# First-layer weights of the single half tiles: read from fixed buffers that are filled on chip

## What was changed

The high parts of the first-layer weights of each single half tile, [128, 2048] bf16, are copied from the weights in SBUF to one of eight buffers in SBUF (`WS`), at addresses known when the program is built. SyncE issues four copies in the first full tiles, four before the last full tile's load, and the ninth among the singles, into the first buffer. `single_hidden` reads the high parts there (four of its six matmuls per step) and the low parts from the weights as before. The buffers lie in the part of `region` that the scatter used earlier; `region` grows by 256 columns, and the block of zeros for TensorE's idle matmuls becomes a view of `zero`.

```diff
@@ -50,6 +50,7 @@
 SHARED = N_TOK // TILE
 ROW = 2 * D + 4
 N_SC = 6
+N_WS = 8
 ZERO = -(-POSITIONS * ROW // 2 // TILES)
 ADDS = 2 * FULL + SINGLE
 HEAD = 11
@@ -59,7 +60,7 @@
 ALL_W = (EXPERTS + 1) * EW
 W_CHUNKS = TILES
 CHUNK = ALL_W // W_CHUNKS
-REGION = 14592
+REGION = 14848
 SCRATCH = 8192
 NEG = -0.5
 EPS = 1e-5
@@ -124,11 +125,11 @@
         expert_f = sb("expert_f", [P, SLOT_TILES], F32)
         warm = sb("warm", [P, 1], F32)
         expert_i = sb("expert_i", [P, SLOT_TILES], I32)
+        idle = zero[:, 0:D // 2].bitcast(HALF)
         ident = const[:, C_ID:C_ID + P]
         mask = const[:, C_MASK:C_MASK + CW]
 
 
-        idle = sb("idle", [P, D], HALF)
         region = sb("region", [P, REGION], F32)
         at = {"A": 0, "B": 0}
 
@@ -197,7 +198,9 @@
                 .rearrange("p (t n) -> p t n", t=GROUP) for i in range(N_SC)]
         sc = [region[:, sc_at + i * GROUP * ROW // 2:sc_at + (i + 1) * GROUP * ROW // 2].bitcast(HALF)
               .rearrange("p (t n) -> p t n", t=GROUP) for i in range(N_SC)]
-        assert sc_at + N_SC * GROUP * ROW // 2 <= REGION
+        WS = [region[:, sc_at + i * KC * FF // 2:sc_at + (i + 1) * KC * FF // 2].bitcast(HALF)
+              for i in range(N_WS)]
+        assert sc_at + N_SC * GROUP * ROW // 2 <= REGION and sc_at + N_WS * KC * FF // 2 <= REGION
         assert r_at >= sc_at + GROUP * ROW
 
         bank = [ctx.enter_context(nc.psum_tensor(f"bank{i}", [P, 512], F32)) for i in range(8)]
@@ -238,6 +241,7 @@
             sem("s_r"), sem("s_hot"), sem("s_rank"), sem("s_below"), sem("s_pow"), sem("s_slots"), sem("s_experts"))
 
         ld_mark, ld_XS = sems("ld_mark", 2), sems("ld_XS", 4)
+        ld_WS = sems("ld_WS", N_WS)
         ld_XT, ld_b2, ld_res, st_y = sems("ld_XT", 2), sems("ld_b2", 2), sems("ld_res", 2), sems("st_y", 2)
         ld_sc, st_sc = sems("ld_sc", N_SC), sems("st_sc", N_SC)
         st_add, ld_acc, st_own, st_out = sem("st_add"), sems("ld_acc", HEAD), sems("st_own", 2), sem("st_out")
@@ -387,6 +391,7 @@
                     sp.dma_start(one(res_v, t - 4), x2[k % 4]).then_inc(st_res[k % 4], 16)
                 if live(t, 0):
                     if isinstance(t, int) and t == 0:
+                        sp.wait_ge(s_idle, 1)
                         sp.wait_ge(s_zero, 1)
                         sp.dma_start(res_d[N_TOK:N_TOK + 2 * P].rearrange("(h p) n -> p h n", p=P),
                                      zero[:, 0:2 * D].rearrange("p (h n) -> p h n", h=2)).then_inc(st_zero, 16)
@@ -433,6 +438,14 @@
 
                 sp.wait_ge(s_h, 8 * (HEAD + FULL + (q - 3 if q >= 4 else q % 2 - 1)))
                 sp.dma_start_transpose(XS[q % 4], single_rows[q]).then_inc(ld_XS[q % 4], 16)
+
+            def load_first_weights(q):
+
+                n = FULL + q
+                if q >= N_WS:
+                    sp.wait_ge(s_h, 8 * (HEAD + n - N_WS + 1))
+                e = sp.value_load(expert_i[0:1, n:n + 1], min_val=0, max_val=EXPERTS - 1)
+                sp.dma_start(WS[q % N_WS], W[:, bass.ds(sp.snap(e * EW), KC * FF)]).then_inc(ld_WS[q % N_WS], 16)
 
             def load_single_mark(n, p):
 
@@ -526,10 +539,14 @@
             for n in range(2, 4):
                 load_slot(n, (HEAD + n) % 2)
                 load_b2(HEAD + n, n)
+                for q in range(2 * (n - 2), 2 * (n - 1)):
+                    load_first_weights(q)
             with loop(sp, 4, FULL - 1, 2) as n0:
                 for j in range(2):
                     load_slot(n0 + j, (HEAD + j) % 2)
                     load_b2(n0 + (j + HEAD), n0 + j, j)
+            for q in range(N_WS // 2, N_WS):
+                load_first_weights(q)
             load_slot(FULL - 1, (HEAD + FULL - 1) % 2)
             load_b2(HEAD + FULL - 1, FULL - 1)
             load_single(0)
@@ -539,6 +556,8 @@
                     load_single(n + 2 - FULL)
                 load_single_mark(n, (HEAD + n) % 2)
                 load_b2(HEAD + n, n)
+                if FULL + N_WS <= n + 2 < SLOT_TILES:
+                    load_first_weights(n + 2 - FULL)
             for i in range(TAIL, TAIL + 2):
                 load_XT(i, i % 2, i - SLOT_TILES)
             wait(sp, s_h, 8 * (TAIL + 1))
@@ -607,7 +626,7 @@
             def keep_busy(n):
 
                 for _ in range(n):
-                    pe.matmul(X2B[:, D:2 * D], idle[:, 0:P], idle[:], start=True, stop=True)
+                    pe.matmul(X2B[:, D:2 * D], idle[:, 0:P], idle, start=True, stop=True)
 
             def router_weights():
 
@@ -763,12 +782,17 @@
 
                 i, q = HEAD + n, n - FULL
                 if f == 0:
+                    pe.wait_ge(ld_WS[q % N_WS], 16 * (q // N_WS + 1))
                     pe.wait_ge(ld_XS[q % 4], 16 * (q // 4 + 1))
+
+                def own(part, o):
+                    return W[:, bass.ds(base + (ALL_W + o), P)] if part else WS[q % N_WS][:, o:o + P]
+
                 pe.wait_ge(s_g, 8 * i + f - 3)
                 for m, (part, xpart) in enumerate(terms):
                     for c in range(KC):
                         mm = pe.matmul(H[f % 4][:, 0:P],
-                                       W[:, bass.ds(base + (part * ALL_W + c * FF + f * P), P)],
+                                       own(part, c * FF + f * P),
                                        XS[q % 4][:, xpart * KC + c, :],
                                        start=(m == 0 and c == 0), stop=(m == len(terms) - 1 and c == KC - 1))
                 mm.then_inc(s_h, 1)
@@ -1041,8 +1065,8 @@
                     dve.wait_ge(s_r, 4)
                     dve.tensor_tensor(wout[1][:, :, D:RW], new, wout[0][:, :, D:RW], ALU.subtract).then_inc(s_rwo, 1)
 
-            dve.memset(idle[:], 0.0).then_inc(s_idle, 1)
-            dve.memset(zero[:], 0.0).then_inc(s_zero, 1)
+            dve.memset(zero[:, 0:D // 2], 0.0).then_inc(s_idle, 1)
+            dve.memset(zero[:, D // 2:ZERO], 0.0).then_inc(s_zero, 1)
             for j in range(2):
                 dve.memset(vx[j][:, :, P:CW], 1.0)
                 dve.memset(ek[j][0][BUCKET:P], 0.0)
```

## The computation

```python
logits = xf @ router_w.T + router_b
sel_w, sel_idx = jax.lax.top_k(softmax(logits), 2)      # 8 experts, 2 for each token
comb = ...  # the two weights, scaled to sum 1
def _ffn(x, w1, b1, w2, b2):                             # 256 -> 1024 -> 256
    return gelu(x @ w1.T + b1) @ w2.T + b2
out = shared_ffn(xf) + sum(comb[:, e] * _ffn(xf, *expert[e]) for e in range(8))
x = layernorm(x + out)
```

## Baseline

| | |
|---|---|
| time, median of 3 runs | 750.82 us (748.54 to 750.86) |
| profiled execution | 746.07 us, span 744.2 us |
| TensorE matmul busy | 725.4 us, 97% of the span |
| ScalarE, GpSimd, VectorE busy | 455.2, 385.8, 381.2 us |
| granted TensorE clock, mean | 0.999 |
| first layer of the singles (L770) | 432 matmuls, 621.3 to 682.6 us |
| DMA engines, 600 to 620 us | 0.36 busy, 51 GB/s |

### Its profile

One profiled execution on the slowest core, in us unless ns is written; L12 is line 12 of the kernel. 1 busy time (PEld: TensorE's weight loads), 2 busy tenths in 40 slices (PEclk: granted clock), 3 DMA queues, 4 the chain that ended last, 5 costly groups with the idle time before them and its releaser, 6 DMA issues.

```text
span 744.2 us, 22239 instructions
## 1 busy us (share of the span) xinstructions
PE 725.4 (97%) x6434; PEld 604.3 (81%) x6435; DVE 381.2 (51%) x1077; ACT 455.2 (61%) x1013; POOL 385.8 (52%) x429
## 2 busy tenths in 40 slices
PE   8899999998999999999999999999999999999996
PEld 6677676776888888888888888888888887788885
DVE  5788888887853333333333333333333333333566
ACT  4888888887455554555455545545554554665575
POOL 2888887885377774233343334333433333333487
PEclk9999999999999999999999999999999999999999
DMA  7788888885699994333443344334433443453754
GB/s 245 231 282 282 274 273 273 284 274 154 143 307 280 274 254 114 73 52 57 69 71 51 57 68 71 51 57 69 71 53 57 67 64 50 67 59 60 210 158 142
DMA packets 143934, 106.94 MB, mean 144 GB/s; under 512 B 79864, under 2 KB 133008, under 8 KB 143888
## 3 DMA queue, kind: packets, MB, share of 16 engines
q1 hardware_dynamic: 130592, 88.59, 44.4%
q0 software_dynamic: 13296, 17.77, 14.4%
HBM read 49.88 MB, written 42.88 MB: 125 GB/s over the span
## 4 chain that ended last, share of the span: by engine, by line
PE 82%; DMA 4%; POOL 4%; DVE 4%; issue 3%; ACT 3%; SPq 1%; DVEq 0%; POOLq 0%; ACTq 0%
PE bank L734 31%; PE bank L753 31%; PE bank L603 5%; PE bank L784 4%; PE bank L770 4%; DMA region<-in_ffn 3%; PE bank L594 3%; POOL weights L1331 2%; PE bank L674 2%; PE bank L688 2%; DVE region L1201 1%; POOL region L1419 1%; DMA region<-in_wqkvT 1%; ACT region L828 1%; PE bank L636 1%
## 5 line engine op out<-in xcount | busy, mean ns | idle before, releaser
L841 ACT ACTIVATE region<-bank,b 128x256 f32<-128x256 f32 (+1 forms) x448 | 202.8, 453 | 240.3 <-PE bank L734 188.6
L1201 DVE TENSOR_TENSOR region<-region 128x512 bf16<-128x512 f32 (+1 forms) x224 | 145.6, 650 | 224.6 <-ACT region L828 224.2
L734 PE MATMUL bank<-region,weights 128*128 128x256 bf16 x2256 | 254.6, 273 | 1.9 <-issue 0.7
L753 PE MATMUL bank<-weights,region 128*128 (+1 forms) x2208 | 250.9, 273 | 0.5
L734 PEld LDWEIGHTS bank<-region,weights 128*128 (+1 forms) x2256 | 218.2, 98 | 33.3 <-issue 6.5
L753 PEld LDWEIGHTS bank<-weights,region 128*128 128x128 bf16 x2208 | 213.7, 98 | 28.6 <-DVE region L1201 1.4
L1397 POOL DMA_INDIRECT residual_rows<-region,row_slot x71 | 114.3, 1609 | 136.9 <-DVE region L1243 119.7
L828 ACT ACTIVATE region<-region 128x512 bf16<-128x512 f32 (+1 forms) x224 | 131.7, 588 | 5.5 <-PE bank L753 3.7
L1382 POOL TENSOR_SCALAR row_slot<-mark,const 128x1 int32<-128x1 f32 x71 | 23.4, 335 | 123.7 <-DMA residual_rows<-region,row_slot 83.5
L1368 POOL DMA_INDIRECT slot_rows_split<-region,slot_i x64 | 65.6, 1025 | 28.2 <-issue 19.2
L1331 POOL TENSOR_TENSOR weights<-region,weights 128x1152 f32 (+1 forms) x32 | 76.1, 2378 | 3.1 <-ACT weights L851 3.1
(11 more groups left out here) (145 smaller groups left out, 613.0 us busy)
## 6 DMA issues: line engine op xcount, KB each, us to landing
region<-in_ffn SPq DMA_DIRECT2D x32, 576.0 KB, 4.4
slot_rows_split<-zero SPq DMA_DIRECT2D x31, 286.5 KB, 4.3
region<-token_rows_split SPq DMA_DIRECT2D x16, 512.0 KB, 5.7
region<-residual_rows SPq DMA_DIRECT2D x27, 256.0 KB, 5.8
region<-b_with_shared SPq DMA_DIRECT2D x40, 128.0 KB, 3.2
region<-in_xT SPq DMA_DIRECT2D x16, 256.0 KB, 4.5
region<-in_x SPq DMA_DIRECT2D x32, 128.0 KB, 4.2
token_rows_split<-region SPq DMA_DIRECT2D x32, 128.0 KB, 4.1
```

The lines of the kernel that those rows point to most:

```text
L734: mm = pe.matmul(H[f % 4][:, 0:TILE], weights(part * ALL_W + c * FF + f * P, P), XT[p][:, xpart * KC + c, :], start=(m == 0 and c == 0), s ...
L753: mm = pe.matmul(Y[h][:, 0:D], src[:, f, h * P:(h + 1) * P], w2, start=(f == 0 and part == 0 and src is hh), stop=(f == FC - 1 and src is hl))
L841: act.activation(hf[f // 2 % 2][:, f % 2, columns(n)], H[f % 4][:, 0:width], ACT.Gelu_apprx_tanh, bias=bias).then_inc(s_g, 1)
L1201: dve.tensor_tensor(hl[:, 2 * g:2 * g + 2, columns(n)], hf[g % 2][:, :, columns(n)], hh[:, 2 * g:2 * g + 2, columns(n)], ALU.subtract).the ...
```

## Expected

TensorE's sequencer, issuing computed addresses, was taken to bound the single half tiles. Over 64 blocks 4.9 to 7.7 us gained, 1 us off for copies and adds, 5.5 us expected: 745.3 us, range 742.5 to 749.0.

## Timing with the edit

Change in run time: -1.3%.

| | before | after |
|---|---|---|
| time, median | 749.75 us (4 runs) | 740.36 us (4 runs, 737.89 to 741.49) |
| profiled execution: time, span | 746.07, 744.2 us | 741.49, 739.6 us |

The ratio of after to before is 0.987, with a 95% interval of 0.9849 to 0.989: the change saves 9.4 us. The prediction was 745.3 us, with a range from 742.5 to 749.0. The direction was right; the gain is larger than the range allowed. The forecast was counted from a median of 750.82 us of three runs; the fourth run of the kernel before brought that to 749.75.

A forecast was written before the change was run, and what follows sets the result against it.

The forecast's parts named there:

- the missing time was in issuing addresses: Single half tiles: 0.12 us a block above the array's pace was read as TensorE's sequencer, with register additions before matmuls.
- the block would reach 0.665 us: Single half tiles: a block at the array's pace would take 0.34 + 3 x 0.108 = 0.665 us.
- a block took 0.785 us before: Single half tiles before the change: one block read at 0.79 us (640.73 to 641.52), 0.785 us in the sum.
- Nine additions of at least 19 ns each: TensorE's sequencer, block of the singles: nine register additions, at least 19 ns each; four removed give at least 76 ns.
- at most 68 ns for a pair of load and matmul: TensorE's sequencer: bound from a full tile's block, 12 pairs and 9 additions in 0.99 us, (0.99 - 0.785)/3 a pair.
- the lower end of the gain: Singles: at least 4 x 19 = 76 ns a block given back, 4.9 us over 64 blocks.
- its own upper end: Singles: at most 120 ns a block, down to the array's pace, 7.7 us over 64 blocks.
- One microsecond off for the copies and the adds: Deduction of 1 us from the gain for the added 512 KB copies and GpSimd's add chain, which comes close to binding.
- their chain: GpSimd's indirect add, next row list and two short operations: about 5.7 us per tile, against 5.6 us available after.
- The strongest way to the other side: Four copies hold the last full tile's transposed load and adds fall behind: 8 us of stalls, 753 us; slower 0.04.

## Afterwards

### Why the prediction named the right cause and too small a gain

The main cause: while single half tiles run, TensorE's pace was set by its sequencer, which spends about 0.13 us on each register addition that forms an address: in the trace before no two of them start less than 124 ns apart, and the mean is 131 ns. The change removes two of six additions per block of nine matmuls, and the block falls from 0.820 to 0.670 us, the array's own pace: over 64 blocks that is 9.6 us, against 9.4 us measured between the medians. With the addresses still taken from registers but those two additions gone (that kernel reads the same 128 columns each time), it took 739.8 us. With the weights in the new buffers and the additions back, it took 750.0 us. The forecast had this cause and the direction right; two sizes in its sum failed, the length of the block before and what the additions cost.

Blocks that don't begin a tile, by the number of additions in them, give the whole picture. The array needs about 0.665 us in any case, so the price of one addition shows only where their sum is longer.

| additions | mean block, us | for each addition, us | kernel |
|---|---|---|---|
| 8 | 1.065 | 0.133 | a second base register |
| 6 | 0.807 | 0.135 | before |
| 5 | 0.680 | array's pace | one sum left out |
| 4 | 0.666 | array's pace | after |
| 4 | 0.664 | array's pace | two sums left out, operands computed |

Point by point:

- **That the missing time was in issuing addresses: right.** The argument was that the same six first-layer matmuls that took 0.44 us in a block of the singles ran at 57 ns each inside the last full tile. The Trainium skill ("TensorE: Matmul & The Clock Gate", section "Back-to-back issue gap") gives about 81 ns per pair of load and matmul at 128 columns in sustained streams. The trace has 57 ns in this program, so the slower blocks were no limit of loads and matmuls.
- **That the block would reach 0.665 us: right.** It measures 0.670 on average and 0.66 in the steady part.
- **That a block took 0.785 us before: this step failed.** It came from one place in the timeline. Over all 64 blocks the mean is 0.820 us, with single blocks between 0.745 and 1.145. The trace before showed it: GpSimd's adds, one a tile of eight blocks, started 6.5 us apart in the same stage, which is 0.81 us a block, and I used that figure only for the adds. The term is mis-sized by 64 x 0.035 = 2.2 us. The adds before, besides the one at 659.68:

```profile
666.22 1.63 POOL L1397 DMA_INDIRECT residual_rows<-region,row_slot  x1 [1.30 <-DVE region L1243]
672.70 1.62 POOL L1397 DMA_INDIRECT residual_rows<-region,row_slot  x1 [1.98 <-DVE region L1243]
```

- **Nine additions of at least 19 ns each, and at most 68 ns for a pair of load and matmul: this step failed too.** The count was wrong and the bounds were far from the costs. There are six additions, at 0.13 us each, and a pair costs the sequencer next to nothing: with eight additions, blocks of twelve and of nine pairs take 1.07 and 1.065 us. The bound took the 0.99 us of a full tile's block for the sequencer's time, while there the array was the slower of the two; that left nearly all of the cost to the pairs and made the lower end of the gain 4.9 us. With the right split there is one end, the whole way to the array's pace. The forecast took 6.5 us before deductions, where its own upper end was 7.7: another 1.2 us. The Trainium skill (same page, section "Step-by-step: what each phase is for") says that a hardware decoder, where it is switched on, passes matmuls and weight loads on without the sequencer's own code. The trace agrees in so far as pairs cost almost nothing beside additions; what happens inside the sequencer no run here shows.
- **One microsecond off for the copies and the adds: about half.** The one full tile in which the copies begin is 0.5 to 0.6 us longer in the three kernels that have them than in the five that don't; the three also share the new layout of SBUF, so that the copies are the cause is likely and not shown. The four copies ahead of the last full tile delayed nothing: from its first matmul to the first block of the singles is 14.9 us in both traces. The adds went from 6.5 to 5.27 us a tile, faster than the 5.7 us that I had read as their chain, and held nothing up.
- **The strongest way to the other side, the four copies holding up the last full tile's load so that stalls of 8 us eat the gain: didn't happen.** The 14.9 us above are the same in both traces.

With the mean block before, the array's pace that the forecast had, and its own deduction, the sum is 64 x (0.820 - 0.665) - 1 = 8.9 us, or 741.9 us, against 740.4 us measured. Of the 1.5 us that are left, 1.1 lie in the time that it was counted from: 750.8 us by three runs, 749.75 by four.

### What to carry to other kernels

Where TensorE reads at run-time addresses, count the distinct sums per block in the compiled order, at 0.13 us each here, and set them against the array's time for that block; the larger one is the pace. In the last full tile twelve matmuls (0.99 us of array time) hid six sums; the nine of a single half tile (0.665 us) did not. What has to go is the sum, not the register operand: a fixed copy does it, but so should any order or layout in which fewer sums are formed (no run tried one), and once the array's pace is reached more fixed addresses bring nothing. Take the mean of a stage from its first and last start, never from one well-behaved block.

### What the runs showed of the hardware that I had not expected

- A register addition in TensorE's stream takes about 0.13 us (124 ns at least from one start to the next, though its record lasts 46 ns), more than a 256-column matmul (108 ns from start to start), while a pair of load and matmul takes next to none of the sequencer's time. Operands that come from registers cost nothing measurable: 0.669 us a block against 0.670 with four of them fixed.
- Loading a register from SBUF, with two more register instructions, cost TensorE about two thirds of a microsecond. It made the first block of a tile 1.81 us long against 1.065 us of its neighbours, of which 0.07 us is there without it; and in the kernel that loads a zero ahead of the last full tile, the tile before it took 11.66 us, against 11.01 in the kernel after.
- In six of the eight profiled executions the granted clock was 0.72 to 0.75 in the window from 178 to 184 us, at the change from attention to experts, and the first shared tile took 12.24 to 12.62 us there; in the two others (the kernel before and the one with fixed addresses and no copies) it was 1.00 and the tile took 10.94 and 10.95 us. The means are mixed of 1.2 and 2.4 GHz. In the four microseconds before the window TensorE was matmul-busy for 3.35 us in the kernel after and for 1.82 us in the kernel before, whose clock did not fall; what decides it no run here shows. This moves a profiled execution by 1.3 to 1.7 us whatever the kernel.
